# A graph layer and an attention layer: turned adjacency from the host, maxima straight from the slab on 64-row tiles, loop written out

### What does this kernel compute?

```python
def L0(x, a, kernel):                      # x (16,512,256), a (16,512,512)
    out = relu((a @ x) @ kernel)
    return out * (any(x != 0, axis=-1))
def L1(x, mask, adj, dist, W_qkv, W_out, b_out):
    q, k, v = heads(x @ W_qkv)             # 8 heads of 64
    dots = where(m2, q @ k.T * 64**-0.5, -big)
    attn = softmax(dots) * 0.33 + 0.33 * where(m2, adj, 0) + 0.33 * exp(-where(m2, dist, big))
    return (attn @ v) @ W_out + b_out
h = maximum(layernorm(x), 0); x = x + L0(h, adj, kernel)
h = maximum(layernorm(x), 0); x = x + L1(h, nodemask, adj, adj, W_qkv, W_out, b_out)
```

### What does the change do?

- The host gives adj with its last two axes swapped. The 16 transposes of a graph on TensorE are gone; ScalarE and VectorE read the adjacency from SBUF. For all graphs but the first the low part is formed on GpSimd in two halves of 128x1024.
- `maxima_step` reads the slab: the two heads of a pair lie on partitions 0 to 63 and 64 to 127, and one step has one 64-row matmul for each. The slab holds four pairs, `qm` is gone, and ka, qa, km and qb are single, so the DMAs of the next graph wait for this graph's scores.
- The mask row is not in the maxima any more. Instead the columns of masked nodes in hT are replaced by a mean over the graph's nodes: `key_mean` (8 matmuls of one column) on TensorE and `mask_keys` (a predicated copy of 128x1024) on VectorE.
- The loop is written out.

```diff
-F_ADJ, F_T, F_Y, F_H2, F_V, F_U, F_USES = 0, 4, 6, 8, 14, 22, 24
-F_PAIR = (10, 12, 18, 20)
+F_T, F_Y, F_H2, F_V, F_U, F_USES = 0, 2, 4, 10, 18, 20
+F_PAIR = (6, 8, 14, 16)
...
-M_ORDER = "p3 s p0 p1 u p2 f".split()
-M_USES, M_FIRST = 7, 2
+M_ORDER = "p3 s p0 k p1 u p2 f".split()
+M_USES, M_FIRST = 8, 3
...
-        slab = sb("slab", [P, 2, 2, 2, N], F16)
-        qm = sb("qm", [P, 4, N], F16)
+        slab = sb("slab", [P, 2, 2, PAIRS, N], F16)
+        mask_all = sb("mask_all", [P, 2, N], F16)
+        mask_cols = sb("mask_cols", [P, B, NT], F16)
+        mean_cols = sb("mean_cols", [P, B, NT], F16)
...
-        ka = sb("ka", [P, 2, HEADS, N], F16)
-        qa = sb("qa", [P, 2, HEADS, N], F16)
-        km = sb("km", [P, 2, HEADS, N], F16)
-        qb = sb("qb", [P, 2, HEADS, N], F16)
+        ka = sb("ka", [P, HEADS, N], F16)
+        qa = sb("qa", [P, HEADS, N], F16)
+        km = sb("km", [P, HEADS, N], F16)
+        qb = sb("qb", [P, HEADS, N], F16)
...
-        LOOP = (1, B - 3)
-
         def entries(eng, body, first):
 
             first()
-            body(0, 0)
-            with eng.Fori(0, (LOOP[1] - LOOP[0]) // 2) as turn:
-                for k in range(2):
-                    body(turn * 2 + (1 + k), (1 + k) % 2)
-            for b in range(LOOP[1], B):
+            for b in range(B):
                 body(b, b % 2)
...
-                wait(sp, f_full, F_USES * (f - 1) + F_T)
+                wait(sp, adj_sum, NT * f)
+                wait(sp, adj_lo, 2 * f)
...
             def move_heads(f, p, g):
 
                 sp.wait_ge(f_free[0], f_count(f, F_PAIR[2 * g + 1]))
                 sp.wait_ge(f_free[1], f_count(f, F_PAIR[2 * g + 1] + 1))
-
-
-                if g == 1:
-                    sp.wait_ge(s_full[1], s_max(f, 0, 7) + 1)
-                for tile, rows, which, part, done in (
-                    (km, 0, K, HI, keys_moved), (qm, 0, Q, HI, keys_moved),
-                    (qa, 0, Q, HI, moved), (qa, DH, Q, HI, moved), (qb, 0, Q, LO, moved),
-                    (ka, 0, K, HI, moved), (ka, DH, K, LO, moved),
+                for half in range(2):
+                    wait(sp, s_full[half], s_score(f - 1, 4 * g + 3, half) + 1 if after_first(f) else 0)
+                row = bias_rows[f].unsqueeze(0).unsqueeze(0)
+                sp.dma_start(km[DH:DH + 1, 4 * g:4 * g + 4, :], row.to_broadcast([1, 4, N])).then_inc(moved[g], 16)
+                for tile, rows, which, part in (
+                    (qa, 0, Q, HI), (ka, 0, K, HI), (qa, DH, Q, HI), (ka, DH, K, LO), (qb, 0, Q, LO), (km, 0, K, HI),
                 ):
                     for odd in range(2):
-                        src = slab[DH * odd:DH * odd + DH, which, part, :, :]
-                        if tile is qm:
-                            dst = qm[0:DH, odd:4:2, :]
-                        else:
-                            dst = tile[rows:rows + DH, p, 4 * g + odd:4 * g + 4:2, :]
-                        sp.dma_start(dst, src).then_inc(done[g], 16)
+                        src = slab[DH * odd:DH * odd + DH, which, part, 2 * g:2 * g + 2, :]
+                        dst = tile[rows:rows + DH, 4 * g + odd:4 * g + 4:2, :]
+                        sp.dma_start(dst, src).then_inc(moved[g], 16)
...
-            def adj_transposes(f, jt):
-                if jt == 0:
-                    pe.wait_ge(adj_loaded, 16 * (f + 1))
-                bank = f_bank(f, F_ADJ + jt)
-                for it in range(NT):
-                    last = nc.tensor.transpose(bank[:, it * P:(it + 1) * P],
-                                               adj_sb[:, it, jt * P:(jt + 1) * P], ident[:])
-                last.then_inc(f_full, 1)
-
             def adj_h1(f, ft):
 
                 if ft == 0:
-                    both_evacuated(f, F_T - 1)
+                    pe.wait_ge(adj_lo, 2 * (f + 1))
...
+            def key_mean(f):
+
+                pe.wait_ge(h_hi, 2 * f + 2)
+                if not after_first(f):
+                    pe.wait_ge(mean_cols_ready, 4)
+                wait(pe, m_free, m_mean(f))
+                for ft in range(KT):
+                    for it in range(NT):
+                        last = nc.tensor.matmul(m_ps[:, ft:ft + 1], h_s[:, HI, it, ft * P:(ft + 1) * P],
+                                                mean_cols[:, f, it:it + 1], start=it == 0, stop=it == NT - 1)
+                last.then_inc(m_full, 1)
+
             def queries_keys(f, pair, which):
                 if pair == 0 and which == Q:
                     both_evacuated(f, F_H2 + 1)
+                    pe.wait_ge(m_free, m_mean(f) + 1)
...
             def maxima_step(f, p, g, j):
 
-                h = 4 * g + j // 2
-                if j == 0:
-                    if g == 0:
-                        pe.wait_ge(bias_moved, 16 * (f + 1))
-                    pe.wait_ge(keys_moved[g], 4 * 16 * (f + 1))
+                t, it = 2 * g + j // NT, j % NT
+                if it < 2:
+                    pe.wait_ge(f_hi, hi_count(f, F_PAIR[t] + K))
                 wait(pe, s_free[j % 2], s_max(f, g, j))
-                for k in range(2):
-                    it = 2 * (j % 2) + k
-                    last = nc.tensor.matmul(s_ps[:, j % 2, k, :], qm[0:DH + 1, h % 4, it * P:(it + 1) * P],
-                                            km[0:DH + 1, p, h, :], start=True, stop=True)
+                for odd in range(2):
+                    rows = slice(DH * odd, DH * odd + DH)
+                    last = nc.tensor.matmul(s_ps[:, j % 2, odd, :], slab[rows, Q, HI, t, it * P:(it + 1) * P],
+                                            slab[rows, K, HI, t, :], start=True, stop=True)
                 last.then_inc(s_full[j % 2], 1)
 
             def maxima_transpose(f, g):
...
-                if front:
-                    adj_transposes(f, 0)
                 scores(b, p, 1, 1)
-                if front:
-                    adj_transposes(f, 1)
                 attend(b, p, 0, 0)
                 attend(b, p, 0, 1)
                 maxima_step(b, p, 1, 7)
-                if front:
-                    adj_transposes(f, 2)
-                    adj_transposes(f, 3)
                 scores(b, p, 2, 0)
...
                     h2_transposes(f, 3)
+                    key_mean(f)
...
-            def adj_parts(f, p, jt):
+            def adj_high(f, half):
+                act.wait_ge(adj_loaded, 16 * (f + 1))
+                jts = slice(2 * half, 2 * half + 2)
+                nc.scalar.activation(adjT[:, HI, jts, :], adj_sb[:, jts, :], ACT.Copy).then_inc(adj_hi, 1)
+
+            def adj_exponential(f, p, jt):
                 if jt == 0:
+                    act.wait_ge(adj_loaded, 16 * (f + 1))
                     act.wait_ge(par_ready, f + 1)
-                i = F_ADJ + jt
-                act.wait_ge(f_full, F_USES * f + i + 1)
-                nc.scalar.activation(adjT[:, HI, jt, :], f_ps[:, i % 2, :], ACT.Copy)
 
                 wait(act, g_lo, NT * f + jt - 1)
-                nc.scalar.activation(e_sb[:, jt % 2, :], f_ps[:, i % 2, :], ACT.Exp, scale=-1.0,
-                                     bias=par[:, p, 1, jt:jt + 1]).then_inc(f_hi, 1)
+                nc.scalar.activation(e_sb[:, jt % 2, :], adj_sb[:, jt, :], ACT.Exp, scale=-1.0,
+                                     bias=par[:, p, 1, jt:jt + 1]).then_inc(adj_exp, 1)
...
-                if pair == 0 and which == Q:
-
-                    wait(act, moved[1], 10 * 16 * f)
-                    wait(act, keys_moved[1], 4 * 16 * f)
-                if pair == 2 and which == Q:
-                    act.wait_ge(moved[0], 10 * 16 * (f + 1))
-                    act.wait_ge(keys_moved[0], 4 * 16 * (f + 1))
-                split_hi(f, F_PAIR[pair] + which, slab[:, which, HI, pair % 2, :], scale=1 / W_SCALE)
+                if pair % 2 == 0 and which == Q:
+
+                    wait(act, moved[pair // 2], MOVES * 16 * f)
+                    wait(act, s_full[1], s_max(f - 1, pair // 2, 7) + 1 if after_first(f) else 0)
+                split_hi(f, F_PAIR[pair] + which, slab[:, which, HI, pair, :], scale=1 / W_SCALE)
...
+            def adj_low(f, half):
+                dve.wait_ge(adj_hi, 2 * f + half + 1)
+                jts = slice(2 * half, 2 * half + 2)
+                nc.vector.tensor_tensor(adjT[:, LO, jts, :], adj_sb[:, jts, :], adjT[:, HI, jts, :],
+                                        ALU.subtract).then_inc(adj_lo, 1)
+
             def adj_parts(f, p, jt):
+                dve.wait_ge(adj_exp, NT * f + jt + 1)
+                e = e_sb[:, jt % 2, :]
+                nc.vector.scalar_tensor_tensor(e, adj_sb[:, jt, :], par[:, p, 0, jt:jt + 1], e,
+                                               ALU.mult, ALU.add).then_inc(adj_sum, 1)
+
+            def g_high(f, jt):
+                dve.wait_ge(adj_sum, NT * f + jt + 1)
                 if jt == 0:
-                    dve.wait_ge(par_ready, f + 1)
-                i = F_ADJ + jt
-                split_lo(f, i, adjT[:, LO, jt, :], adjT[:, HI, jt, :])
```

(130 more changed lines are left out.)

49 lines of the change are left out of this document (32 added, 17 removed).

### Where does the old version spend its time?

How to read it: one execution, slowest core, us unless ns; L and a number is a source line. 1 busy time by engine, 2 the same in 40 slices (tenths; PEclk the granted TensorE clock), 3 DMA queues, 4 the chain that set the end, 5 groups by cost and what they waited for, 6 DMA issues and landing times.

```text
span 1375.9 us, 31526 instructions
## 1 busy us (share of the span) xinstructions
PE 1254.0 (91%) x11929; PEld 768.8 (56%) x11929; DVE 1099.8 (80%) x1837; ACT 824.2 (60%) x1259; POOL 583.6 (42%) x316
## 2 busy tenths in 40 slices
PE   4779999998999899989899989999899999999997
PEld 2335665655566465554655645565565655656565
DVE  5768887896878867889687877888689787878974
ACT  4248475664757557475474746757466574856653
POOL 2126344361643525335263543626336362543601
PEclk9889999999999989999999999999999999999998
DMA  4220503223050330502305032240512315041220
GB/s 153 70 54 12 145 17 99 72 71 102 2 142 28 76 97 6 149 18 71 101 22 134 17 97 75 54 117 2 131 42 70 101 28 142 2 118 52 55 70 17
DMA packets 93070, 97.48 MB, mean 71 GB/s; under 512 B 9570, under 2 KB 84450, under 8 KB 92898
## 3 DMA queue, kind: packets, MB, share of 16 engines
q1 hardware_dynamic: 92898, 95.21, 25.9%
HBM read 27.86 MB, written 8.40 MB: 26 GB/s over the span
## 4 chain that ended last, share of the span: by engine, by line
PE 41%; issue 27%; POOL 15%; DVE 10%; ACT 4%; DMA 2%; SPq 0%; POOLq 0%; ACTq 0%; DVEq 0%
PE f_ps L402 20%; POOL p_s L1384 9%; PE s_ps L494 5%; PE s_ps L515 3%; PE s_ps L517 3%; PE o_ps L402 2%; PE o_ps L535 2%; POOL h_s L1368 2%; PE o_ps L539 2%; PE o_ps L537 2%; POOL rstd L1364 2%; ACT p_f L822 2%; POOL gT L1372 1%; PE m_ps L549 1%; POOL x L1379 1%
## 5 line engine op out<-in xcount | busy, mean ns | idle before, releaser
L1384 POOL TENSOR_TENSOR p_s<-p_f,p_s 128x1024 f16<-128x1024 f32 x168 | 365.8, 2181 | 505.2 <-ACT p_s L829 370.4
L1092 DVE TENSOR_REDUCE maxima<-s_ps 128x2 f32<-128x1024 f32 x256 | 307.2, 1218 | 52.4 <-PE s_ps L494 52.3
L822 ACT ACTIVATE p_f<-s_ps 128x1024 f32<-128x1024 f32 x256 | 259.8, 1021 | 82.6 <-PE s_ps L517 43.8
L535 PE MATMUL o_ps<-vh,p_s 128*128 128x65 f16 x2048 | 209.0, 195 | 20.2 <-issue 12.7
L535 PEld LDWEIGHTS o_ps<-vh,p_s 128*128 128x128 f16 x2048 | 189.0, 98 | 54.2 <-issue 37.5
L515 PE MATMUL s_ps<-qa,ka 128*128 128x512 f16 x512 | 200.4, 391 | 20.4 <-ACT p_f L822 11.8
L539 PE MATMUL o_ps<-vh,p_s 128*128 128x65 f16 x2048 | 209.0, 195 | 10.9 <-issue 10.9
L537 PE MATMUL o_ps<-vl,p_s 128*128 128x64 f16 x2048 | 208.8, 194 | 0.0
L829 ACT ACTIVATE p_s<-p_f 128x1024 f16<-128x1024 f32 x192 | 200.9, 1056 | 11.8 <-PE o_ps L539 5.2
L517 PE MATMUL s_ps<-qb,km 66*128 66x512 f16 x512 | 200.3, 391 | 0.0
L402 PE MATMUL f_ps<-hT,wqkv 128*128 128x512 f16 x768 | 182.5, 384 | 15.5 <-DVE hT L1017 7.3
(11 more groups left out here) (89 smaller groups left out, 1962.4 us busy)
## 6 DMA issues: line engine op xcount, KB each, us to landing
adj_sb<-in_adj SPq DMA_DIRECT2D x16, 1024.0 KB, 5.5
qa<-slab SPq DMA_DIRECT2D x128, 128.0 KB, 2.4
ka<-slab SPq DMA_DIRECT2D x128, 128.0 KB, 2.4
xin<-in_x SPq DMA_DIRECT2D x16, 512.0 KB, 4.0
km<-slab SPq DMA_DIRECT2D x64, 128.0 KB, 2.4
qm<-slab SPq DMA_DIRECT2D x64, 128.0 KB, 2.4
qb<-slab SPq DMA_DIRECT2D x64, 128.0 KB, 2.4
out<-x SPq DMA_DIRECT2D x16, 512.0 KB, 2.8
```

Source lines behind the costliest of these rows:

```text
L535: nc.tensor.matmul(dst, hi, vh[:, p, jt, h, 0:DH + 1], start=jt == 0 and it == 0, stop=False, skip_group_check=True)
L822: nc.scalar.activation(p_f[:, half, :].rearrange("p (k n) -> p k n", k=2), s_ps[:, half], ACT.Exp, scale=DH ** -0.5).then_inc(s_free[half], 1)
L1092: nc.vector.reduce_max(maxima[:, 4 * g + j // 2, its], s_ps[:, j % 2], AX_X).then_inc(s_free[j % 2], 1)
L1384: nc.gpsimd.tensor_tensor(p_s[:, h % 2, half, LO, :], p_f[:, half, :], p_s[:, h % 2, half, HI, :], ALU.subtract).then_inc(p_lo[half], 1)
```

### What were the times without the change?

| what | before |
|---|---|
| time, median of 3 runs (lowest to highest) | 1383.42 us (1378.13 to 1384.46) |
| profiled execution: its time, its span | 1377.74 us, 1375.9 us |
| PE (TensorE matmul) busy | 1254.0 us, 91% |
| DVE (VectorE) busy | 1099.8 us, 80% |
| ACT (ScalarE) busy | 824.2 us, 60% |
| POOL (GpSimd) busy | 583.6 us, 42% |
| mean granted TensorE clock | 0.972 |
| chain of waits, by engine | PE 41%, issue 27%, POOL 15%, DVE 10%, ACT 4%, DMA 2% |
| HBM traffic | 26 GB/s over the span |

### What was predicted before the run?

TensorE and VectorE were taken to bound the kernel in turn, VectorE during a graph's first maxima. 1383 - 18 (loop) - 52 (work spared) + 26 (mean over keys) = 1339 us; predicted 1338 us, range 1295 to 1375 us.

### What happened to the run time?

Change in run time: +1.9%.

| | before | after |
|---|---|---|
| time, median of 4 runs (lowest to highest) | 1383.94 us (1378.13 to 1390.35) | 1409.64 us (1402.51 to 1422.26) |
| ratio to before, 95% interval | 1 | 1.0194 (1.0109 to 1.0280) |
| profiled span | 1375.9 us | 1406.9 us |
| mean granted TensorE clock | 0.972 | 0.955 |
| mean body, second norm to second norm | 82.37 us | 84.22 us |

The change made the kernel slower by 1.9%, 25.7 us in the medians.

What follows compares the result with a forecast made beforehand.

Steps and rivals of the forecast that it cites:

- the term of 52 us: Stretch where TensorE is full: overlapped second maxima, no transposes, adjT low parts off VectorE; 3.5 us a graph, 52 us saved.
- The loop, 18 us: At each turn's start TensorE stands 2.51 and 1.89 us on issue; writing the loop out gives 18 us back.
- A GpSimd that idles there: In the same stretch, VectorE's low parts of adjT, 2.7 us a graph, go to a GpSimd idle there.
- The mean over the keys, 26 us: Ahead of head 4 key_mean waits 1.3 us for h_s; mask_keys takes 1.2 us; partly hidden, 1.7 us a graph, 26 us.
- Single key and query tiles: Single tiles make the next graph wait for scores that end long before; given no cost.
- The strongest way to slower: 64-row pairs don't overlap, GpSimd's queue delays probabilities' low parts, key_mean with mask_keys costs 4 us a graph: about 1395 us.

### Why was the prediction wrong?

I forecast 1338 us, from 1383 - 18 (loop) - 52 (TensorE and VectorE work spared) + 26 (mean over the keys), which is 1339 us; it came to 1409.64 us, outside the range of 1295 to 1375 us.

The main cause of the slower kernel is the work that came for the two things taken away: the mean over the keys with its predicated copy, and the low part of the adjacency, now on GpSimd. With both left out, the changed kernel took 0.972 of the time before instead of 1.019, 66 us less, and a body 4.93 us less. This outweighs the 33.3 us that writing out the loop alone brings. The step that failed most is the term of 52 us.

- **The loop, 18 us: right direction, too small.** I counted TensorE's two gaps, 4.4 us a turn. Written out alone, the kernel went from 1373.85 to 1340.51 us. Bodies with a turn's start took 85.4 to 89.2 us instead of 79.7 us; behind one such turn's first gap, which ends at 654.3 us, TensorE ran at half speed for about 7 us of the stretch from 654 to 662 us, which I had not priced.
- **The stretch with the second maxima, the transposes and the low parts of the adjacency, 52 us saved: the step that failed most.** The whole term came out as a loss: without the mean over the keys the changed kernel took 1365.67 us, 25 us more than the 1340.51 us of the kernel before with only its loop written out, on the same chip. The 64-row pairs overlap as said (96.7 instead of 147.3 us) and the transposes are gone. But I took TensorE for full there, and it waits for VectorE: for the last maximum of a graph it stands 2.2 us, 34.4 us in all, where it stood 2.3 us in all before. With the maxima issued twice and the transposes put back, 5.6 us a graph of matmuls, the body took 83.96 us against 84.22 us, and the ratio rose by only 0.009, not told from none. With less to do TensorE's clock also falls more: 127 us at half speed against 32 us in the kernel before with its loop written out, and 65 us with that work put back. Two bodies of equal VectorE work took 82.23 us at a clock of 1.00 and 84.98 us at 0.96. With both new pieces left out, what is left of the savings is 0.46 us a graph, 7 us, not told from none.
- **"A GpSimd that idles there": wrong as a free place.** GpSimd had the time, but it holds up VectorE instructions that work in SBUF alone: the copy of par, the 16 columns of node parameters, went from 0.17 to 0.98 us and back to 0.17 us without the low part. Where the mean was out too, leaving out the low part took the ratio from 0.995 to 0.972, 32 us; left out alone, it took it from 1.019 to 1.011, with intervals that overlap. When ScalarE's high parts of the adjacency were put behind those of another tile, uT, so that the low parts met the sums of e (adjacency times a parameter, plus its exponential) and the casts of these sums on VectorE, the ratio rose to 1.060, perhaps in part because TensorE also waited longer for ScalarE (35.4 us for 17.7 us ahead of the maxima).
- **The sums of e and their casts, not priced at all.** Each sum takes 1.23 us instead of 0.74 us. It reads two tensors from SBUF now, where one was in PSUM; but a sum with GpSimd idle still takes 0.74 us, and one beside a GpSimd subtraction of 128x1024 takes 2.29 us. With four casts (0.90 for 0.51 us) and the copy of par, VectorE has 0.486 x 4 + 0.388 x 4 + 0.815 = 4.3 us a graph more, against the 2.7 us that left it. The sums are as long without the low part, as they meet other GpSimd work too; what they cost in time was not run. The kernel without both additions takes 0.972 with sums of 1.23 us: they may have eaten part of the savings, but they do not explain that the kernel became slower.
- **The mean over the keys, 26 us: right mechanism, too small.** TensorE stands 1.85 us for the cast of h_s, where I read 1.3 us, and the predicated copy takes 1.22 us, as estimated. Left out alone, the ratio falls from 1.019 to 0.995, 34 us, and a body is 2.73 us shorter; without the low part too it is 54 us (1390.61 to 1336.95 us). I had hidden part of it; in fact the shift also puts a cast of e beside a GpSimd instruction, 2.35 us for one of 0.41 us.
- **Single key and query tiles, nothing:** no wait for them stands among TensorE's longer ones; they were not run alone.
- **The strongest way to slower** that I gave, 1395 us, had one of its three parts, the higher price for the mean. The pairs did overlap, and GpSimd's longer queue did not delay the low parts of the probabilities: TensorE's wait for them is 1.7 us in the whole run of either kernel. GpSimd cost time in another way, through VectorE. So the possibility of a slower kernel stood there with 8 in 100, but not its cause.

The sum by the ratios, each step against the one before: -0.022 for the loop, -0.007 for all that is in neither of the two additions, +0.023 for the low part on GpSimd, +0.025 for the mean, together +0.019. In us of 1384 these are -30, -9, +32 and +34, together +27, beside 25.7 us between the medians.

### What carries over to other kernels?

Before giving work to an engine that idles, look at what the other engines do in SBUF at that time: GpSimd's idle time was not free for VectorE. Less work on an engine with a high busy share brought little where it waits for another one in that stretch, and on TensorE the added idle time may be paid in clock. A new small instruction in the middle of an in-order queue costs the wait for its input, so look up when that input is ready before placing it.

### What did the runs show of the hardware?

- A turn of the loop cost far more than TensorE's gaps: 5.7 to 9.5 us (85.4 to 89.2 less 79.7), with 4.4 us of gaps.
- A VectorE copy of 128x16 took 1.04 us beside a GpSimd subtraction, 0.17 us without; a cast of 128x512 took 2.35 us, 0.41 us without; a sum of two 128x512 tensors in SBUF 2.29 us, 0.74 us without.
- A pair of 64-row matmuls on separate row halves took 0.39 us together, two 65-row ones 0.60 us.
- Extra matmuls that nobody reads cut the time at half clock from 127 to 65 us, with a body of 83.96 us against 84.22 us and a ratio higher by 0.009, not told from none.
- The same standstill of TensorE, 2.18 and 2.17 us, was followed by a clock of 0.50 in one body and of 1.00 in the next.
